# Attention plan on eight cores: the transpose of a unit's maxima moved ahead of other ready work

## What was changed

In the list of candidate entries of the plan, the smallest (start, rank) wins. Items had rank 2, couples rank 1, mixes 0 or 4. Now a turn has rank 0, so that it wins against everything that could start at the same planned time, unless that has rank 0 too and stands ahead. The time that the plan allows VectorE for the last fold of a unit's maxima goes from 500 to 250 ns, so turns count as ready 250 ns sooner. No instruction is added or removed apart from what the plan puts elsewhere or fills in (short filler matmuls ahead of the first mix).

```diff
         if pending:
             pending = [(max(ready, pick(homes(entry))[0]), rank, entry) for ready, rank, entry in pending]
             start, _, entry = min(pending, key=lambda p: (p[0], p[1]))
-            choices.append((start, 2, "item", entry))
+            choices.append((start, 0 if entry[0] == "turn" else 2, "item", entry))
...
                 if i + 1 == len(maxes[units[u][1]]):
-                    dve += 500.0
+                    dve += 250.0
                     neg_at[u] = dve + HOP
                     turns.append(u)
```

## What the kernel has to compute

```python
x = x + _L0_attn_ref(_layernorm(x), wq, wk, wv, wo)      # 16 heads of 16, causal
x = x + _L0_ffn_ref(_layernorm(x), w1, w3, w2)           # ternary weights
x = x + _L1_attn_ref(_layernorm(x), Wq, Wk, Wv, Wo, bo)  # 32 heads, 8 groups
x = x + _L1_ffn_ref(_layernorm(x), U, V, W1, b1, W2, b2) # soft mixture of 8 experts

def _L0_attn_ref(x, wq, wk, wv, wo):
    ...
    scores = jnp.einsum('bhqd,bhkd->bhqk', q, k) / np.sqrt(HD)
    scores = jnp.where(causal, scores, -jnp.inf)
    prob = jax.nn.softmax(scores, axis=-1)
    out = jnp.einsum('bhqk,bhkd->bhqd', prob, v)
    ...
    return out @ wo.T
```

## Baseline

| what | before |
|---|---|
| median, lowest, highest of 3 | 410.22, 408.24, 418.62 us |
| the profiled execution's own time | 408.21 us |
| span of the slowest core (all cores) | 406.4 us (403.2 to 406.4) |
| PE, busy | 370.1 us (91%) |
| DVE, busy | 297.4 us (73%) |
| ACT, busy | 217.5 us (54%) |
| mean granted clock over the cores | 0.952 to 0.962 |

### Its profile

The page is one execution under the profiler, slowest core; times in us unless marked ns, Lnnn a source line. Parts: engine busy times, 40 slices in busy tenths (PEclk is TensorE's granted clock), DMA queues, the critical chain, the costliest instruction groups (busy, mean ns, idle before and its releaser), DMA issues. The chain is left out here.

```text
span 406.4 us, 7125 instructions; the slowest of 8 cores (403.2 to 406.4 us)
## 1 busy us (share of the span) xinstructions
PE 370.1 (91%) x2634; PEld 233.4 (57%) x2634; DVE 297.4 (73%) x495; ACT 217.5 (54%) x369; POOL 105.8 (26%) x127
## 2 busy tenths in 40 slices
PE   8999979999999996978999797699899999999986
PEld 8763643354454452436787675555557466565585
DVE  2528996678878866475757689259999999997763
ACT  1322525566767775562655565186456565587421
POOL 0056000000000000000565013057355464586300
PEclk9999985799999997798999999699999999999999
DMA  7335409604300000000960084614353843730010
GB/s 145 104 102 132 80 3 255 124 15 80 65 19 3 4 2 2 2 0 2 284 237 0 0 178 111 166 40 119 80 144 87 241 101 89 179 83 26 27 52 26
DMA packets 21741, 34.62 MB, mean 85 GB/s; under 512 B 5128, under 2 KB 12296, under 8 KB 21580
## 3 DMA queue, kind: packets, MB, share of 16 engines
q1 hardware_dynamic: 20524, 32.59, 31.9%
q0 software_dynamic: 768, 1.18, 1.3%
q10 hardware_dynamic: 416, 0.40, 0.4%
HBM read 14.96 MB, written 0.72 MB: 39 GB/s over the span
## 5 line engine op out<-in xcount | busy, mean ns | idle before, releaser
L674 ACT ACTIVATE a_probs<-psum 128x512 f32<-128x512 f32 (+2 forms) x160 | 79.3, 557 | 50.5 <-PE psum L735 28.2
L557 DVE TENSOR_REDUCE a_part_max<-psum 128x2 f32<-128x1024 f32 (+2 forms) x80 | 86.1, 1114 | 15.1 <-PE psum L743 10.2
L1364 ACT ACTIVATE arena<-psum 128x896 f32<-128x896 f32 (+4 forms) x48 | 38.9, 810 | 47.7 <-PE psum L1633 47.1
L1330 POOL TENSOR_TENSOR arena<-arena,keep_sb 128x128 f32<-128x128 f32 x64 | 50.3, 804 | 30.3 <-ACT arena L1386 30.3
L1454 DVE TENSOR_TENSOR arena<-arena 128x896 f32<-128x896 f32 (+6 forms) x52 | 48.5, 933 | 3.5 <-PE psum L1654 1.2
L735 PE MATMUL psum<-a_q,a_k 50*128 50x512 f32 (+3 forms) x192 | 42.1, 452 | 5.4 <-DMA a_q<-a_max_low 2.4
L836 PE MATMUL psum<-a_probs,a_values 128*17 128x512 f32 (+3 forms) x384 | 43.3, 526 | 1.0 <-ACT a_out_sb L686 1.0
L735 PEld LDWEIGHTS psum<-a_q,a_k 50*128 50x128 f32 x192 | 20.0, 195 | 40.1 <-ACT a_probs L674 34.6
L1632 PE MATMUL psum<-queries,keys_hh 128*128 128x512 f32 (+4 forms) x96 | 36.9, 390 | 6.7 <-DMA queries<-a_q_low 5.9
L2006 POOL CAST keys_hh<-arena 112x1024 fp32r<-112x1024 f32 x1 | 1.0, 1041 | 159.8 <-DMA arena<-key_aux 159.8
L1654 PE MATMUL psum<-arena,a_values 128*64 128x512 f32 (+7 forms) x256 | 41.1, 424 | 1.1 <-POOL arena L1330 1.0
(11 more groups left out here) (192 smaller groups left out, 657.4 us busy)
## 6 DMA issues: line engine op xcount, KB each, us to landing
keys_hh<-a_k_high SPq DMA_DIRECT2D x26, 128.0 KB, 2.3
queries<-a_q_high SPq DMA_DIRECT2D x26, 128.0 KB, 2.4
a_raw<-w SPq DMA_DIRECT2D x3, 768.0 KB, 7.9
arena<-wq SPq DMA_DIRECT2D x1, 2048.0 KB, 12.6
a_wo<-wo SPq DMA_DIRECT2D x8, 256.0 KB, 2.8
queries<-a_q_low SPq DMA_DIRECT2D x13, 128.0 KB, 2.3
keys_la<-a_k_low SPq DMA_DIRECT2D x12, 128.0 KB, 2.4
rows<-x SPq DMA_DIRECT2D x4, 256.0 KB, 7.8
```

The source lines that it names most:

```text
L557: nc.vector.reduce_max(part_max[:, u % 2, s, :, pair:pair + per, qb], scores, AXIS.X).then_inc(free, 1)
L674: nc.scalar.activation(to[:, pair:pair + per, par, :], score_bank(c, par, per * (512 - q0)).rearrange("k (b n) -> k b n", b=per), ACT.Exp, ...
L1330: nc.gpsimd.tensor_tensor(part, part, keep[:, :].unsqueeze(1).broadcast_to([P, REP, OB]), ALU.mult).then_inc(masks_done, 1)
L1364: nc.scalar.activation(to, scores, ACT.Tanh, scale=1.0 / (30.0 * HD1 ** 0.5)).then_inc(tanhs_done, 1)
```

## A guess before measuring

The prediction took TensorE to bound the kernel where the change acts. From 410.2 us it took 3 for the last unit's gap and 3.5 for the clock, and added 0.5 for waiting turns: 404.0 us, range 399.0 to 411.0.

## On the chip

Change in run time: +0.96%.

The kernel takes 413.0 us (median of 14 runs) against 409.38 us before (median of 14). The ratio is 1.0096, with a 95% interval of 1.0071 to 1.0122: slower by about 3.9 us. From here on "before" is core 7 of its profile, "after" is core 6, the slowest of each.

A forecast was written before the change was run, and what follows sets the result against it.

The forecast's parts named there:

- TensorE bounds this stage: Layer 0's attention: TensorE is busy nearly all the time, so reordering ready work gives nothing; only where it runs dry.
- its gap and low clock: Last unit, 150 to 160 us: 3 of 3.8 us idle saved; 3.5 of 5.1 us credited for the clock drop after.
- The earlier seven turns are off the path: Turns of the units before the last: moving them gives nothing, as their couples come long after.
- Turns that wait for the fold: Turns made to wait for VectorE's fold, where before only one waited, 0.8 us: 0.5 us more allowed in all.
- The way to the other side: Seven turns each block TensorE's queue 0.8 us; gaps or shuffled early order bring low clock, last gap half closed: about 414 us.

## Afterwards

### Why the prediction failed: right on the last turn, wrong that the rest of the plan stands still

The forecast was 404.0 us (399.0 to 411.0), faster than before; measured were 413.0 us, 0.96% slower than before. **The main cause of the slowdown** is the smaller time allowance for VectorE's fold of the maxima, 250 instead of 500 ns in the model that lays out the list. It re-ordered the work around the first unit, though no turn needed it. The first couple moved ahead of two maxima, the fillers dropped out of the plan, and TensorE stood idle for 2.3 to 3.1 us ahead of that couple, with its granted clock at half behind it (0.50 to 0.54 from 46 to 86 us on the slowest core; before, 1.00 from 46 to 56 us). With the 250 ns alone, and the rank as before, the kernel takes 419.7 us, 2.6% more than before; the same kernel with ten filler matmuls in that gap takes 414.5 us, about 6.1 us less by the ratios. Taking the eight fillers out of the kernel before, and nothing else, costs 6.6 us. In the changed kernel itself the same ten fillers gave back 1.6 to 4.3 us, depending on which runs are compared: seven of eight cores of its profiled execution held the clock to 56 us, and the eighth, which set the time, did not. So the gap and the low clock behind it are shown as a cause. How much of the early loss is theirs, and how much belongs to the rest of the new order, is known only roughly.

**TensorE bounds this stage, and only a place where it runs dry can give time.** Right. The same rule holds the other way: the change made a new place where it runs dry.

**The last turn would run about 3.5 us earlier, and its gap and low clock would give back 6.5 us together.** Right in mechanism; the size is open. The turn starts 0.52 us after the start of the fold instead of 4.25, the wait for the rows of maxima falls from 2.37 to 0.43 us, and on every core of the profiled execution the clock stays at 1.00 from 150 to 170 us. In the new order, moving the last turn is worth 419.7 against 413.0 us, 6.7 us, as predicted. In the old order it gave 4.8 us (0.9 to 8.8) with the last turn moved alone, and 1.7 us (0 to 3.3) with the rank for all turns. In those two kernels the clock still fell between 150 and 170 us on one and on five of the eight cores. The Trainium skill ("DMA: Bandwidth & Descriptors", "Rules for kernel authors") advises to issue a transfer early, compute, and wait on its semaphore late, so that its fixed cost is overlapped; the trace agrees, with 1.9 us less wait for an issue moved up by 3.7 us. What this step left out is that the last output now waits 3.0 us for VectorE, where it was 1.6: VectorE, in its own strict order, has the third pass of ternary signs (1.01 + 1.82 us) ahead of it. Counted from the last fold, TensorE came to this output 7.2 us sooner than before and VectorE only 5.7 us sooner.

**"The earlier seven turns are off the path", 0.5 us in all.** This is the step that failed. It was true of the turns and false of the change. The turn of unit 0 ran at about the same time as before (37.95 us against 37.64) and bought nothing, as a part of its rows is issued from ScalarE's queue behind the last projection (the low part at 43.13 us, while the turn was over at 38.2). But a plan is one chain of decisions: with 250 ns less, the turn of unit 0 moved two entries up, to entry 28 and ahead of half a projection, and nearly everything behind it changed. I read the two lines of the diff as two ways to say "the turn goes earlier". They are not: with the rank alone the list is unchanged up to entry 76 and the kernel takes 407.5 us.

**Turns that wait for the fold.** They waited 2.1 us in five pieces, where one waited 0.8 us. That is 1.3 us more, not the 0.5 allowed. It is not what decided: between 36 and 66 us they waited 0.4 us, where it was 0.8, and 1.3 us more in all are small against the 11.3 us by which the last fold comes later.

**The way to the other side.** The prediction named a shuffled early order with a further stretch of low clock, at 414 us, and the kernel took 413.0. But it hung this on turns that block the queue for 0.8 us each, and put it above the top of its range, 411 us. The number came out right by luck: the stretch of low clock came, but its source was another. And the top of the range was too low for a way to the other side that was named.

**The rest of the early order** costs about 1.1%: that is what the kernel with the 250 ns alone still loses against before once its gap is filled. TensorE there waits 2.7 us for VectorE's maxima between 36 and 66 us, where it waited 0.9. In the new order VectorE has no maxima at hand while the first couple is waited for: on core 0 with the 250 ns alone it sits idle 1.72 us ahead of the maxima at 46.40 us. The low clock also lasts longer (0.69 from 76 to 86 us, where it was 1.00). How the 1.1% divides between the waits and the clock is not shown; both are read from the trace, and no run separates them. Nor do the parts add up to a check of their own: 4.6 (order) + 6.1 (gap) is the loss of the 250 ns alone, cut in two, and taking off the 6.7 us of the last turn gives the changed kernel's loss by the way these figures were formed. Against the gains in the old order the sum is loose: 10.7 - 4.8 = 5.9 us and 10.7 - 1.7 = 9.0 us, where 3.9 were measured. The first lies within the intervals; why the rank for all turns was worth less in the old order than in the new stays open.

### What to carry to other kernels

When a list is laid out by a greedy model, a change of one number in it is a change of the whole list: compare the two lists entry by entry before pricing the move that was meant, and look first at where their first difference stands. Fillers that compute nothing are part of the schedule; a plan that sees no gap puts none in, and its estimate of when data lands (here 4.3 us after VectorE's split of the turn; measured from there to the couples, 4.0 us for the last unit, but 6.8 us for the first, a part of whose rows is issued by ScalarE) then turns into an idle TensorE and a slow clock. Where a late and an early effect have opposite signs, time each edited line alone: here one line alone was worth -0.4% (0 to -0.8%) and the other +2.6%. And where the metric is the slowest of eight cores, look at all eight: one core whose clock falls hides what the other seven gained.

### What the runs showed of the hardware

**The clock comes back late.** After a wait of 3.07 us the clock was at half (1.2 GHz) from 46 to 86 us on the slowest core, though TensorE was busy for 7.9 to 10.0 us of every 10, and in the window of 76 to 86 us all of it (10.00 of 10.00 at 0.50). Only in the next window did it rise (0.74). In the kernel before the low stretch of 56 to 76 us (0.63 and 0.52) comes to about 17 us at half clock. The Trainium skill ("TensorE: Matmul & The Clock Gate", "What's actually happening") says that the clock has two states, 1.2 and 2.4 GHz, set by how busy the array has been recently; the two levels agree with these rows, and the values between them are windows that hold both.

**Small pieces of idle time can come before it too.** Without the fillers, 1.9 us of idle time in 10, in several pieces, was followed by a clock of 0.50.

**Equal work, unequal clocks.** In one execution of the kernel with the rank alone, two cores with TensorE busy for 9.00 and 9.05 us of 10 had 0.87 and 1.00, which cost the first 1.8 us up to the next layer part. With the gap of the changed kernel filled, two cores had nearly the same pauses behind the fillers (0.38 and 0.23 us on core 7, which also waited 0.23 us ahead of the couple; 0.37 and 0.24 us on core 3), and their clocks from 46 to 56 us were 0.61 and 0.99. A stretch in which the clock falls on some cores only is still paid in full, by the slowest: the changed kernel's cores lie 7.2 us apart, before it was 3.2 us.
